# Down projection of a transformer layer as seven half-depth Strassen products with streamed weights

## Chip, cores and metric

The kernel runs on all 8 cores of one Trainium2 chip, each core with two of the 16 sequences. The metric is the device time of the slowest core in microseconds.

## Reference

One layer of a transformer, normalized after each part: local attention (16 heads of 64, windows of 128 that also look at the window before), then a gated feed-forward part with integer weights.

```python
x = _layernorm(x + _L0_attn_ref(x, W_qkv, W_out))
wg, wu, wd = w_gate / 127, w_up / 127, w_down / 127
gate = jnp.einsum('bsd,hd->bsh', x, wg)
up = jnp.einsum('bsd,hd->bsh', x, wu)
h = jax.nn.silu(gate) * up
x = _layernorm(x + jnp.einsum('bsh,dh->bsd', h, wd))
```

x is [16, 2048, 1024] and the hidden size is 3072. The change concerns the last product, `h` times `wd`.

## The kernel before

A core's 4096 tokens are worked in eight tiles of 512 (`NT`), numbered 0 to 7. Every engine's program is written out by hand, and semaphores tie them together. Two stages alternate.

- The gate/up stage of tile t: 24 chunks of 128 hidden units (`gate_up`, 16 matmuls each). Between chunks stand the q, k and v projections of tile t + 1 (`qkv`, 8 matmuls each). ScalarE takes the silu, VectorE multiplies it into `h_sb` (`h_mul`).
- The attention stage of tile t: eight steps p with scores, `pv` and, at three of them, the output projection `outp`. In each step TensorE also runs one piece of the down projection of tile t - 1 (`down`): 24 matmuls over the whole depth of 3072, for 128 tokens and 512 columns, with the weights `wd` resident in SBUF as bfloat16. VectorE adds the residual and takes statistics (`res_2`), then normalizes (`final`). SP stores the rows.

After the last tile its eight pieces run alone; the last piece is cut into two halves of 256 columns (`down_quarters`, `last_rows`).

GpSimd issues all loads from memory, and each converts from 4-byte numbers to 2-byte ones: `gu_load` (512 KB in SBUF for a chunk, a ring of three), `qk_load` (256 KB, a ring of three), `x16_load` (two halves of the next tile's input of 512 KB each) and `xt_load` (the rows for the residual). In the attention stage the order of these is fixed by the code:

```python
xt_load(4 * t + 1)
if nxt:
    x16_load(t + 1, 0)
    x16_load(t + 1, 1)
    for i in range(3):
        qk_load(t + 1, i)
xt_load(4 * t + 2)
xt_load(4 * t + 3)
```

They go to one software DMA queue, q0. SP issues the stores, the transposes and the rotations for the rotary embedding in the hardware queue, q1. The last tile has no next one and loads its gate and up weights into the places of `x16` and `wv` (`gx_load`).

## Time and profile before

| what | value |
|---|---|
| three runs | 1558.47, 1558.6 and 1558.83 us, median 1558.6 |
| span of the profiled execution (slowest core) | 1556.0 us |
| spans of the eight cores | 1551.5 to 1556.0 us |
| TensorE | busy 98% of the span, granted clock 0.998 |
| VectorE, ScalarE, GpSimd | busy 40%, 30% and 14% |
| read from memory | 316.81 MB a core |

The span is what the profile shows from the first to the last instruction of one execution. That execution's own time was not reported; the median of the three runs lies 2.6 us above its span. Busy shares are averages over stages with different limits, so the stages are read one by one below. A matmul's row counts some 0.16 us at its end in which the next has already begun.

### The profile page before, as it was taken

What the parts mean: (1) busy time and instruction counts of PE and PEld (TensorE: products, weight loads), DVE (VectorE), ACT (ScalarE), POOL (GpSimd) and SP (SyncE); (2) the same over time, 40 slices, a digit from 0 to 9 for tenths busy, and PEclk for the clock granted to TensorE, in tenths of its full rate; (3) what the DMA queues carried; (4) which work ended last, traced back from release to release, by engine and by line L of the source; (5) the groups of instructions that cost most, each with busy time, mean ns of one, the idle gap of its engine ahead of it and who ended that gap; (6) DMA issues with size and microseconds to landing.
All of it is one profiled execution on the core that took longest, in us unless ns stands there. A gap on an engine that the chain in (4) does not pass through costs nothing.

```text
span 1556.0 us, 24118 instructions; the slowest of 8 cores (1551.5 to 1556.0 us)
## 1 busy us (share of the span) xinstructions
PE 1524.3 (98%) x8888; PEld 725.9 (47%) x8888; DVE 623.9 (40%) x1041; ACT 462.8 (30%) x679; POOL 213.5 (14%) x398
## 2 busy tenths in 40 slices
PE   6899999999999999999999999999999999999998
PEld 2444445444454444544445444454445444455444
DVE  0663127423364323632247322572326623266213
ACT  1542233322333223332233322433224322233110
POOL 7002120011101111011110121101111011100100
PEclk9999999999999999999999999999999999999999
DMA  9998985498856989379883898748987489783911
GB/s 150 203 195 157 159 128 111 87 174 155 141 97 97 173 154 142 79 123 167 151 136 70 144 172 143 122 90 136 173 142 129 86 140 170 123 143 80 166 26 55
DMA packets 126531, 205.68 MB, mean 132 GB/s; under 512 B 56528, under 2 KB 64848, under 8 KB 126416
## 3 DMA queue, kind: packets, MB, share of 16 engines
q0 software_dynamic: 62624, 157.31, 64.4%
q1 hardware_dynamic: 63792, 46.82, 11.9%
q8 instruction: 73, 1.20, 0.3%
q14 instruction: 42, 0.34, 0.1%
HBM read 316.81 MB, written 16.78 MB: 214 GB/s over the span
## 4 chain that ended last, share of the span: by engine, by line
PE 95%; DMA 2%; ACT 1%; DVE 1%; issue 0%; POOL 0%; SPq 0%; DVEq 0%; ACTq 0%; POOLq 0%
PE sc L536 42%; PE dn L421 21%; PE dn L490 7%; PE dn L334 5%; PE pvb L334 5%; PE dn L341 3%; PE pvb L341 2%; PE sc L334 2%; PE sc L382 2%; PE pvb L401 2%; DMA wv<-wv_d 1%; DMA gu<-wgu_d 1%; PE sc L341 1%; DMA rotb<-qraw 0%; ACT wd L666 0%
## 5 line engine op out<-in xcount | busy, mean ns | idle before, releaser
L536 PE MATMUL sc<-y_fm,gu 128*128 128x512 bf16 (+1 forms) x2656 | 585.8, 376 | 1.9 <-DMA gu<-wgu_d 1.5
L536 PEld LDWEIGHTS sc<-y_fm,gu 128*128 128x128 bf16 x2656 | 258.5, 98 | 310.4 <-issue 2.8
L901 DVE TENSOR_TENSOR h_sb<-pt,sc 128x512 bf16<-128x512 bf16 x190 | 130.6, 688 | 622.3 <-PE sc L536 590.0
L421 PE MATMUL dn<-wd,h_sb 128*128 128x512 bf16 x1512 | 337.7, 379 | 0.0
L701 ACT ACTIVATE pt<-sc,consts 128x512 bf16<-128x512 f32 x190 | 130.6, 688 | 321.2 <-PE sc L536 321.1
L421 PEld LDWEIGHTS dn<-wd,h_sb 128*128 128x128 bf16 x1512 | 142.6, 98 | 169.7
L666 ACT ACTIVATE pt<-sc,consts 128x1024 f16<-128x1024 f32 x112 | 129.7, 1201 | 214.9 <-PE sc L382 214.9
L1044 POOL DMA_DIRECT2D gu<-wgu_d x165 | 87.7, 531 | 612.0 <-PE sc L536 571.9
L490 PE MATMUL dn<-wo,attn_fm 128*128 128x512 f16 x496 | 112.1, 379 | 0.0
L862 DVE SCALAR_TENSOR_TENSOR r<-dn,consts,y_tm 128x512 f32<-128x512 f32 x62 | 46.6, 751 | 107.7 <-PE dn L421 107.7
L805 DVE TENSOR_TENSOR pt<-pt,mask 128x1024 f16<-128x1024 f16 x112 | 74.6, 686 | 22.8 <-ACT pt L666 21.3
L1031 POOL DMA_DIRECT2D qk<-wqk_d x96 | 51.3, 538 | 214.4 <-PE sc L334 135.0
L334 PE MATMUL pvb<-x,qk 128*128 128x512 f16 x336 | 79.4, 379 | 0.0
L490 PEld LDWEIGHTS dn<-wo,attn_fm 128*128 128x128 f16 x496 | 48.5, 98 | 58.5 <-issue 1.1
L334 PE MATMUL dn<-x,qk 128*128 128x512 f16 x288 | 68.0, 379 | 0.0
L650 ACT CAST qraw<-pvb 128x512 f16<-128x512 f32 x47 | 27.7, 588 | 113.3 <-PE pvb L334 109.2
L650 ACT CAST qraw<-dn 128x512 f16<-128x512 f32 x46 | 27.0, 586 | 111.6 <-PE dn L334 111.6
L794 DVE TENSOR_TENSOR rotb<-rotb,cs 128x1024 f16<-128x1024 f16 x56 | 38.5, 688 | 43.6 <-DMA rotb<-qraw 43.6
L1025 POOL DMA_DIRECT2D xt<-x_tm x30 | 16.3, 555 | 260.9 <-DVE r L841 260.6
L334 PEld LDWEIGHTS pvb<-x,qk 128*128 128x128 f16 x336 | 32.9, 98 | 39.6
L844 DVE BATCH_NORM_STATS2 st<-r 128x6 f32<-128x512 f16 x64 | 44.4, 694 | 6.6
L382 PE MATMUL sc<-q_sb,k_sb 64*128 64x128 f16 x992 | 40.5, 218 | 5.3 <-DVE q_sb L796 5.3
(167 smaller groups left out, 1160.4 us busy)
## 6 DMA issues: line engine op xcount, KB each, us to landing
gu<-wgu_d POOLq DMA_DIRECT2D x165, 512.0 KB, 6.8
qk<-wqk_d POOLq DMA_DIRECT2D x96, 256.0 KB, 7.4
out_tm<-r SPq DMA_DIRECT2D x31, 512.0 KB, 3.5
rotb<-qraw SPq DMA_DIRECT2D x224, 64.0 KB, 5.6
xt<-x_tm POOLq DMA_DIRECT2D x30, 256.0 KB, 6.1
x<-x_fm POOLq DMA_DIRECT2D x14, 512.0 KB, 13.0
wd<-wgu_d POOLq DMA_DIRECT2D x12, 512.0 KB, 70.3
wd<-wd_d POOLq DMA_DIRECT2D x24, 256.0 KB, 10.8
```

What stands on the lines that cost most here:

```text
L334: mm = e.matmul(out=dst, lhsT=wt[:, dc * 128:(dc + 1) * 128], rhs=x_of(t, dc), start=(dc == 0), stop=(dc == DC - 1))
L341: mm = e.matmul(out=dst, lhsT=x_of(t, dc)[:, w * 128:(w + 1) * 128], rhs=wv[:, dc * 1024 + half * 512:dc * 1024 + (half + 1) * 512], start ...
L382: mm = e.matmul(out=sc[:, o0:o0 + 128], lhsT=k_sb[sub * 64:sub * 64 + 64, k0:k0 + 128], rhs=q_sb[sub * 64:sub * 64 + 64, q0:q0 + 128], sta ...
L421: mm = e.matmul(out=bank(D_BANK[p]), lhsT=h_sb[:, hc * TILE + w * 128:hc * TILE + (w + 1) * 128], rhs=wd[:, hc * 1024 + half * 512:hc * 10 ...
L490: mm = e.matmul(out=bank(o_bank(t, w, half)), lhsT=attn_fm[:, f * 128:(f + 1) * 128], rhs=wo[:, f * 1024 + half * 512:f * 1024 + (half + 1 ...
L536: mm = e.matmul(out=bank(b0 + part)[:, w0 * 128:w1 * 128], lhsT=wt[:, part * 1024 + dc * 128:part * 1024 + (dc + 1) * 128], rhs=y_fm[:, dc ...
L650: e.copy(out=raw_of(t, j)[:, (i % 2) * 512:(i % 2 + 1) * 512], in_=src).then_inc(G["qk_ev"], 1)
L666: e.activation(out=pt_of(t, u), in_=sc[:, sb0:sb0 + 1024], func=AF.Exp, bias=consts[:, 0:1], scale=consts[:, 5:6]).then_inc(G["exp"], 1)
L701: e.activation(out=a_sb[hc % 2], in_=bank(gu_bank(t, hc)), func=AF.Silu, scale=consts[:, 1:2]).then_inc(G["silu"], 1)
L805: e.tensor_tensor(out=p3, in0=p3, in1=maskb, op=ALU.min).then_inc(G["mask"], 1)
L901: e.tensor_tensor(out=h_sb[:, hc * TILE:(hc + 1) * TILE], in0=a_sb[hc % 2], in1=bank(gu_bank(t, hc) + 1), op=ALU.mult).then_inc(G["h"], 1)
L1044: e.dma_start(out=gu[r % 3][:], in_=wgu_d[n % HC]).then_inc(gu_ld[r % 3], 16)
```

## The change

Tile 0 keeps the eight pieces. From tile 1 on, the down projection of a tile is the Strassen scheme (in Winograd's form) over two halves of the tokens, of the depth and of the columns. That makes seven products of 256 tokens, a depth of 1536 and 512 columns. A product is 24 matmuls: two token groups of 128 with 12 each. It is cut into three parts of eight matmuls, four for each group, so the two groups' matmuls are interleaved by parts.

- Weights: four combinations of the weight quarters are made once, in tile 1, by VectorE (`weight_comb`), and stored to memory together with three raw quarters (`raw_stores`, 9 stores of 512 KB; `comb_stores`, 12). From then on every part's 512 KB of float16 is loaded by GpSimd into a ring of six places (`dw_load`), 21 loads a tile. The first six of a tile are issued between the last `gu` loads of the gate/up stage; the other 15 follow the parts that free their places.
- Sums: VectorE makes three sums of `h` quarters for each two chunks (`h_sums`) and one more in the attention stage (`h_sum_4`). The first three products accumulate in the same banks and are copied out each time by ScalarE (`down_copy`, 6 copies a tile). GpSimd adds the residual (`add_y`, 8 additions of 128x512). VectorE adds the other products (`down_sum`, 8).
- Statistics and normalization of a tile's rows go to the start of the next gate/up stage, for four rows at once. The output stores follow there.
- `wd`, `h`, `y`, gate and up weights become float16, and `h` is scaled in `h_mul`. After the last tile the seven products run alone, the last one group after the other.

```diff
+D_ORDER = [WB11, WT2, WT3, WT4, WT1, WB22, WB21]
+D_ORDER_END = [WB11, WT2, WT3, WT1, WT4, WB22, WB21]
+D_PARTS = 3
+D_UNITS = 7 * D_PARTS
+D_RING = 6
+END_ROWS = [2, 3, 0, 1]
...
+            def down_part(t, k, part, groups=(0, 1)):
+                which = d_order(t)[k]
+                n = D_UNITS * (t - 1) + D_PARTS * k + part
+                e.wait_ge(dw_ld[n % D_RING], 16 * (n // D_RING + 1))
+                for g in groups:
+                    if part == 0:
+                        down_ready(t, k, g)
+                    for j in range(4):
+                        mm = e.matmul(out=bank(down_bank(t, which, g)), lhsT=h_of(which, 4 * part + j, g),
+                                      rhs=dw_home[n % D_RING][:, j * 512:(j + 1) * 512],
...
-                    d_bank_free(t, p)
-                    down(prev, p, 0, HC)
+                        if p < 6:
+                            for part in range(D_PARTS):
+                                down_part(prev, p, part)
...
+            def dw_load(t, u):
+                n = D_UNITS * (t - 1) + u
...
+                    tb, ub = t - (u < D_RING), (u - D_RING) % D_UNITS
+                    k, part = ub // D_PARTS, ub % D_PARTS
+                    if part < D_PARTS - 1:
+                        e.wait_ge(G["d_part"], 14 * (tb - 1) + 2 * k + part + 1)
+                    else:
+                        e.wait_ge(G["d_mm"], d_base(tb) + 2 * k + 2)
+                which, part = d_order(t)[u // D_PARTS], u % D_PARTS
+                e.dma_start(out=dw_home[n % D_RING], in_=wstr_d[which, part]).then_inc(dw_ld[n % D_RING], 16)
...
+            def down_feed(t, k):
+                for part in range(D_PARTS):
+                    dw_load(t, D_RING + D_PARTS * k + part)
+                if k < 3:
+                    add_y(t, k, 0)
+                    add_y(t, k, 1)
...
                     for i in range(3):
                         qk_load(t + 1, i)
+                if t == 1:
+                    raw_stores()
+                else:
+                    for k in range(4):
+                        down_feed(t - 1, k)
                 xt_load(4 * t + 2)
+                if t > 1:
+                    down_feed(t - 1, 4)
                 xt_load(4 * t + 3)
...
                 for hc in range(HC - 3):
                     gu_load(24 * t + hc + 3)
+                    if t == 1 and hc in (5, 9, 13):
+                        comb_stores((hc - 5) // 4)
+                    if hc >= HC - 3 - D_RING:
+                        dw_load(t, hc - (HC - 3 - D_RING))
...
                     if nxt:
                         rotate(t + 1, j)
+                    if t > 1 and j in (1, 2):
+                        store(t - 1, 2 * j - 2)
+                        store(t - 1, 2 * j - 1)
```

Two places in the order of instructions carry the prediction. The first is GpSimd's queue in the attention stage of a tile from 2 to 6. `x` is `x16`, `wd<-wstr_d` is a weight load into the ring and `s_...` are semaphores. Before:

```order
L1044 DMA gu<-wgu_d 128x2048 [waits s_u_mm] x3
L1025 DMA xt<-x_tm 128x1024 [waits s_s_mm,s_r1]
L1011 DMA x<-x_fm 128x4x512 x2
L1031 DMA qk<-wqk_d 128x1024 [waits s_qk_mm] x3
L1025 DMA xt<-x_tm 128x1024 [waits s_r1] x2
```

In the changed kernel the same place reads:

```order
L1242 DMA gu<-wgu_d 128x2048 [waits s_u_mm] x3
L1223 DMA xt<-x_tm 128x1024 [waits s_s_mm,s_r1]
L1209 DMA x<-x_fm 128x4x512 x2
L1229 DMA qk<-wqk_d 128x1024 [waits s_qk_mm] x3
L1290 DMA wd<-wstr_d 128x2048 [waits s_d_part] x2
L1290 DMA wd<-wstr_d 128x2048 [waits s_d_mm]
L1302 TENSOR_TENSOR r_0<-wd,y_tm 128x512 [waits s_d_cp,s_out_st0]
L1302 TENSOR_TENSOR r_1<-wd,y_tm 128x512 [waits s_d_cp,s_out_st1]
```

The first three streamed weight loads (numbers 6 to 8 of the tile) stand behind the next tile's `x16` and `qk` loads, and the additions stand between one product's loads and the next's.

The second place is TensorE in the same stage, steps 1 and 2. Before:

```order
L401 MATMUL pvb<-vhat,pt 128x65 [waits s_mask]
L401 MATMUL pvb<-vhat,pt 128x65 x15
L382 MATMUL sc<-q_sb,k_sb 128x128 x16
L421 MATMUL dn<-wd,h_sb 128x512 x24
...
L421 MATMUL dn<-wd,h_sb 128x512 [waits s_r2]
L421 MATMUL dn<-wd,h_sb 128x512 x23
```

In the changed kernel, step 2:

```order
L451 MATMUL pvb<-vhat,pt 128x65 [waits s_mask]
L451 MATMUL pvb<-vhat,pt 128x65 x15
L432 MATMUL sc<-q_sb,k_sb 128x128 x16
L508 MATMUL dn<-wd,h_sb 128x512 [waits s_dw_ld0,s_d_cp]
L508 MATMUL dn<-wd,h_sb 128x512 x3
L508 MATMUL dn<-wd,h_sb 128x512 [waits s_d_cp]
L508 MATMUL dn<-wd,h_sb 128x512 x3
L508 MATMUL dn<-wd,h_sb 128x512 [waits s_dw_ld1]
L508 MATMUL dn<-wd,h_sb 128x512 x7
L508 MATMUL dn<-wd,h_sb 128x512 [waits s_dw_ld2]
L508 MATMUL dn<-wd,h_sb 128x512 x7
```

A block of 24 that waited for a free bank at most is now three parts, each of which waits for its own weight load (`s_dw_ld`), and the first part of each group for ScalarE's copy (`s_d_cp`). This product is number 2, and its loads are numbers 6 to 8.

## Rows read from the trace of the kernel before

**Rows 1.** The page: busy time by engine, and the chain that ended last.

```profile
PE 1524.3 (98%) x8888; PEld 725.9 (47%) x8888; DVE 623.9 (40%) x1041; ACT 462.8 (30%) x679; POOL 213.5 (14%) x398
...
PE 95%; DMA 2%; ACT 1%; DVE 1%; issue 0%; POOL 0%; SPq 0%; DVEq 0%; ACTq 0%; POOLq 0%
```

**Rows 2.** Timeline of TensorE, attention stage of tile 3: start, length, line, operands, count.

```profile
607.30 5.35 PE L421 MATMUL dn<-wd,h_sb 128*128 128x512 bf16 x24
612.49 0.65 PE L401 MATMUL pvb<-vhat,pt 128*128 128x65 f16 x16
...
613.63 5.35 PE L421 MATMUL dn<-wd,h_sb 128*128 128x512 bf16 x24
...
661.30 1.89 PE L334 MATMUL sc<-x,qk 128*128 128x512 f16 x8
...
707.09 3.62 PE L536 MATMUL sc<-y_fm,gu 128*128 128x512 bf16 x16
```

**Rows 3.** Timeline of GpSimd in the same tile: when it issued its loads.

```profile
600.83 0.53 POOL L1044 DMA_DIRECT2D gu<-wgu_d  x1 [3.13 <-PE sc L382]
...
601.91 1.51 POOL L1011 DMA_DIRECT2D x<-x_fm  x2
603.39 1.64 POOL L1031 DMA_DIRECT2D qk<-wqk_d  x3
...
697.43 0.53 POOL L1044 DMA_DIRECT2D gu<-wgu_d  x1 [2.91 <-PE sc L536]
```

**Rows 4.** Issue to landing: the two x16 loads, then the three qk loads.

```profile
DMA to landing us min/median/max: 11.5/13.4/15.2
...
DMA to landing us min/median/max: 16.5/17.0/18.0
```

**Rows 5.** Windows of that stage: busy by engine, granted clock, DMA share, GB/s.

```profile
604.00:623.00 19.00, 19.00 (x170) 10.02 (x169) 12.13 (x21) 8.32 (x9) 1.03 (x2) 1.00 1.11 169
624.00:628.00 4.00, 4.00 (x21) 1.81 (x19) 2.00 (x4) 0.00 (x0) 0.00 (x0) 1.00 0.00 0
```

**Rows 6.** SP's store in that stage; DMA queue, 1530 to 1536: packets, MB, share.

```profile
617.52 0.34 SPq L1155 DMA_DIRECT2D out_tm<-r  x1
...
q1 hardware_dynamic: 144, 0.52, 21.3%
```

**Rows 7.** Gate/up stage: queue 390 to 410; window; `gu` landing 720 to 745; queue 745 to 765.

```profile
q0 software_dynamic: 785, 2.63, 81.1%
...
700.00:745.00 45.00, 45.00 (x210) 20.41 (x209) 13.27 (x20) 10.29 (x16) 9.03 (x17) 1.00 1.02 173
...
DMA to landing us min/median/max: 6.3/7.0/8.0
...
q0 software_dynamic: 688, 2.33, 75.1%
```

**Rows 8.** TensorE's first and last work; VectorE's last; a window after the last matmul.

```profile
13.39 1.01 PE L356 MATMUL pvb<-wv,x 128*128 128x512 f16 x2 [13.39 <-DMA wv<-wv_d]
...
16.76 0.61 PE L356 MATMUL pvb<-wv,x 128*128 128x512 f16 x2
...
1546.52 2.78 PE L432 MATMUL sc<-wd,h_sb 128*128 128x256 bf16 x24
...
1549.41 0.48 DVE L883 SCALAR_TENSOR_TENSOR r<-sc,consts,y_tm 128x256 f32<-128x256 f32 x1 [1.60 <-PE sc L432]
...
1551.96 1.00 DVE L894 TENSOR_SCALAR r<-r,ag,rs 128x512 f32<-128x512 f32 x2 [1.17 <-ACT rs L693]
...
1553.00:1555.00 2.00, 0.00 (x0) 0.00 (x0) 0.00 (x0) 0.00 (x0) 0.00 (x0) 0.50 0.69 262
```

**Rows 9.** Groups by line: line, engine, operands, count, busy us, mean ns.

```profile
L862 DVE SCALAR_TENSOR_TENSOR r<-dn,consts,y_tm 128x512 f32<-128x512 f32 x62 | 46.6, 751 | 107.7 <-PE dn L421 107.7
L866 DVE BATCH_NORM_STATS2 st<-r 128x6 f32<-128x512 f32 x62 | 43.0, 694 | 6.4
L650 ACT CAST qraw<-pvb 128x512 f16<-128x512 f32 x47 | 27.7, 588 | 113.3 <-PE pvb L334 109.2 <-DVE k_sb L796 4.0
```

More of the change, by code:

```diff
@@ L9 @@
 F16 = mybir.dt.float16
-BF16 = mybir.dt.bfloat16
 I32 = mybir.dt.int32
@@ new lines, in down_bank @@
+            def down_bank(t, which, g):
+                if t < NT - 1 or which in (WB11, WT2, WT3):
+                    return 6 + g
+                return {WT1: 2, WT4: 0, WB22: 2, WB21: 4}[which] + g
+            def down_part(t, k, part, groups=(0, 1)):
+                which = d_order(t)[k]
+                n = D_UNITS * (t - 1) + D_PARTS * k + part
[6 more added lines that the diff above has]
+                                      rhs=dw_home[n % D_RING][:, j * 512:(j + 1) * 512],
+                                      start=(part == 0 and j == 0 and which not in (WT2, WT3, WB22)),
+                                      stop=(part == D_PARTS - 1 and j == 3), skip_group_check=True)
+                    if part == D_PARTS - 1:
+                        mm.then_inc(G["d_mm"], 1)
+                    elif g == groups[-1]:
+                        mm.then_inc(G["d_part"], 1)
@@ L982, in on_vector @@
                 res_1(t, 2, 1)
-                if nxt:
-                    final(t - 1, 3)
+                if t == 1:
+                    final(0, 3)
                 y_norm(t, 2)
@@ L1064, in on_gpsimd @@
+            def down_feed(t, k):
+                for part in range(D_PARTS):
+                    dw_load(t, D_RING + D_PARTS * k + part)
+                if k < 3:
+                    add_y(t, k, 0)
+                    add_y(t, k, 1)
             for k in range(2):
@@ L1118, in on_gpsimd @@
                             gu_load(24 * t + hc)
+                        if hc >= HC - D_RING:
+                            dw_load(t, hc - HC + D_RING)
+                    for k in range(5):
+                        down_feed(t, k)
                     break
```

461 lines of the change are left out of this document (309 added, 152 removed).

## Prediction

> **What bounds the kernel now.** I read the page first. TensorE is busy for 98% of the span and makes up 95% of the chain that ended last; everything else is below 2% [rows 1]. So time can only be won by giving TensorE fewer instructions, and it is lost wherever TensorE is made to wait. Next I read TensorE's timeline where the change works, the attention stage of a tile: the eight down pieces of the tile before stand between scores and `pv`, back to back, with no idle time [rows 2]. Then I read GpSimd's timeline for the same stage, and the landing times, because the change puts a stream of transfers there [rows 3, 4].
>
> **What is removed.** 24 down matmuls are one block: from 607.30 to the next instruction at 612.49 are 5.19 us, 0.216 us each [rows 2]. A tile has eight such blocks before and seven products of 24 after (two groups of 12 each). Over tiles 1 to 7 that is 7 x 24 = 168 matmuls; the last tile's 48 half-width matmuls count as the 24 that they are worth. Gain: 168 x 0.216 = **36.3 us**. Float16 for bfloat16 is worth nothing either way: eight float16 ones take 1.89 us, and with 16 more at 0.216 that is the 5.35 us of 24 bfloat16 ones, so both go at one pace [rows 2].
>
> **What the products wait for.** Their weights are no longer resident: 21 loads of 512 KB a tile through a ring of six. Six are fetched in the gate/up stage and cover products 0 and 1. Product 2 needs load 6, which is issued when product 0's first part has gone, and that is behind this on GpSimd's queue: one `gu` load, one `xt` load, both `x16` loads and three `qk` loads for the next tile, as the instruction order in the section on the change shows. Before, these are issued from 600.83 to 605.03 [rows 3]. The longer ones land in the order of issue, each once the one ahead of it is through: `x16` at 601.9 + 11.5 = 613.4 and 602.6 + 15.2 = 617.8, `qk` from 603.4 + 16.5 = 619.9 to 604.5 + 18.0 = 622.5 [rows 3, 4]. The DMA engines are full from 604 to 623 and empty from 624 on [rows 5]. Nothing before waits for these transfers; they are wanted at 661.30 [rows 2]. After, load 6 queues behind them, while TensorE wants it where product 2 starts, 613.6 [rows 2] (product 0 and 1 have the length of the two blocks that they replace).
>
> What does a load of 512 KB cost? Before's only float16 load from memory, a table of 256 KB, runs among others and gives no price. Below: a plain store of 512 KB took 21.3% of 6 us = 1.28 us of all 16 engines [rows 6]. Above: a `gu` load of the same size in SBUF, but twice the bytes read, 81.1% of 20 us for 2.63 MB, so 3.2 us for 0.524 MB [rows 7]. I take 1.6, half of the cast load, since the bytes read are half and it lies near the store. The output store issued at 617.52, which shared the engines, moves to the gate/up stage [rows 6], minus 1.3 us. Load 6 lands at 622.5 + 1.6 - 1.3 = 622.8, and TensorE waits 622.8 - 613.6 = **9.2 us** (8.9 to 12.1 by the bounds). Loads 7 and 8 follow 1.6 us apart, faster than the 1.73 us of eight matmuls, so product 2 then runs. Loads 9 to 11 are behind them and land by 630, when product 3 starts; later loads meet empty engines. So there is one wait a tile. It occurs in the attention stages of tiles 2 to 6; tile 7 has no next tile to load for, and tile 1 still runs the old blocks from resident weights.
>
> After such a wait the clock has to be counted. At the end of before, TensorE stops at 1549.3 and the granted clock is 0.50, its 1.2 GHz level, from 1553; at the start, after 13.39 us without work, the first eight matmuls took 3.37 us (13.39 to 16.76) where eight take 1.73 elsewhere [rows 8]. I charge the difference, 1.6 us, once per wait (0 to 1.6). The Trainium skill, "TensorE: Matmul & The Clock Gate", section "HAM oscillation — how this bites in real kernels", tells of a kernel in which every wait for a load of the next operand made the array start again at the low clock. By that rule the 1.6 us come five times, without it not at all, and the sum is 8 us less.
> Five tiles: 5 x (9.2 + 1.6) = **54 us** lost.
>
> **The gate/up stage.** Here the DMA engines have no room: from 700 to 745 they are 102% busy by the sum of both queues, `gu` loads land 7.0 us after issue [rows 7]. A load issued at 697.43 is wanted at 707.09, so 2.7 us are to spare [rows 2, 3]. Four output stores (5.1 us of all engines) move into its first third for tiles 2 to 6. The spare time takes 2.7 of them; I charge 2 us a tile, **10 us** (0 to 5.1 a tile). Six weight loads come into its last third, where q0 is 75.1% busy [rows 7]: 9.6 us against 12 us free in 48, so 0 (with the upper price 19 against 12, 7 us a tile). Tile 1 also stores the weight combinations, 12 x 1.28 = 15.4 us: the first eight fall into the full stretch (10.2 - 2.7 = 7.5), the last four and the six loads nearly fit (1.5). I charge **9 us** (0 to 15.4). The nine stores of raw weights follow the next tile's loads in tile 1's attention stage, where the engines then are empty [rows 5]: 0.
>
> **Work beside it.** ScalarE's six copies a tile (near L650's 588 ns, rows 9) end before `pv` and scores (1.1 us, rows 2) are over. VectorE loses 8 sums of 751 ns, 8 statistics of 694 and 4 normalizations in the attention stage [rows 9] and gets 8 sums and one subtraction of 3072 columns (at most 4.5 us at the sums' pace); the rest moves to the gate/up stage, where it is idle two thirds of the time [rows 7]. There it also gets 18 sums of halves of `h` a tile, at most 0.75 each. With half of that cover gone nothing would wait; I charge 0. GpSimd's eight additions a tile of 128x512 have no row: VectorE's take 0.75 [rows 9]; four in a row must end before the next product, 6 us later, so up to 1.5 us each cost nothing. At 3 us each the second half of the output projection would start some 4.7 us late (12 + 0.75 - 6.3 - 1.73), in six tiles.
>
> **The end.** Today 6.7 us lie between TensorE's last matmul (1549.3) and the span's end; the last sum starts at 1549.41, the final normalization 2.55 us later [rows 8]. After, both rows 0 and 1 come from the last product, row 1's half 2.6 us after row 0's, but VectorE does row 0 first: the 2.55 us grow by a sum of 0.75 for 0.48 and two statistics of 0.69 for one of half the width (1 us more) to 3.8, and with the step before and 1.0 for the normalization to 4.9 us [rows 8, 9]. Row 1 starts 2.3 us late and its chain is 1.2 longer: **3.4 us** (1 to 5).
>
> **Sum.** 1556.0 - 36.3 + 54 + 10 + 9 + 3.4 = 1596.1 us of span. The three runs' median lies 2.6 above the profiled span, so **1598 us**.
>
> **Rivals.** (1) *Load 6 does not wait for its turn*: if transfers in one queue shared the engines, it would land some 7 us after issue like a `gu` load [rows 7], in time. Then 36.3 are won and 22.4 lost: 1545 us, or 1526 if the gate/up stage holds as well. This is the case on the other side; it decides when load 6 lands before some 616.5, a wait of 3 us a tile (5 x 2.8 + 22.4 = 36.4). Against it speak five transfers that landed in order of issue; for it, that the two `x16` loads are slow, 4.4 us from the one to the other against 3.2 for a `gu` load of the size, so they may not fill the engines. (2) *A weight load costs as much as a cast load*, 3.2 us: then products 2 to 5 run at the pace of their 15 loads (48 us against 28 from 613.6 on), 20 us a tile instead of 9.2: so with tile 7's 8 us 1558.6 - 36.3 + 108 + 22.4 = 1653. The store's 1.28 speaks against it. (3) *GpSimd's additions are late*, 3 us each: 6 x 4.7 = 28 more, 1626. The Trainium skill, "GPSIMD Engine Reference", section "Elementwise — side-by-side cycle accounting", has additions there at 1.96 times VectorE's time, an estimate of 1.5 us here, which would leave the sum alone.
>
> **Chances.** One wait of 7 to 13 us a tile with part of the smaller losses, 1575 to 1625: 0.72. (1) 0.18, of which 0.03 within 0.2%; (2) 0.06; (3) 0.04. From no change a measurement of this kernel can tell about 0.2%, 3 us. Faster 0.15, same 0.03, slower 0.82. The range 1538 to 1630 takes the first case, (3) and the upper part of (1); the first case alone gives 1575 to 1625.
>
> **What would show it.** Right: in tiles 2 to 6 TensorE idles once, ahead of product 2, on a weight load, 9 us, with a granted clock below 1 behind it; in tile 7 not. 168 fewer matmuls, at 0.216. Small idle stretches on `gu` in tile 1 from the fifth chunk on. Wrong: load 6 landing some 7 us after issue while `x16` is under way (then rival 1), or weight loads over 2.5 us apart in a full queue (rival 2).

## The result and the profile after

The changed kernel takes 1667.7 us in the profiled execution; against the kernel before on the same chip the ratio is **1.069 (1.058 to 1.079)**, slower. (All times here are of executions in which both dies ran alike; the median of all six, 1696 us, is not.) The forecast was 1598 us, at most 1630. The direction and the main mechanism held, the size did not.

The page of the changed kernel answers to [rows 1]: TensorE's busy time is up by 16 us although it has fewer matmuls, and it no longer fills the chain that ended last; transfers are 18% of it.

```profile
PE 1540.5 (92%) x8696; PEld 714.7 (43%) x8696; DVE 734.4 (44%) x1183; ACT 476.9 (29%) x685; POOL 370.9 (22%) x622
...
HBM read 393.84 MB, written 27.79 MB: 253 GB/s over the span
...
PE 73%; DMA 18%; issue 3%; POOL 2%; DVE 2%; ACT 1%; SPq 0%; DVEq 0%; POOLq 0%; ACTq 0%
```

The spans now differ from core to core, 1640.0 to 1666.0 us, where before they lay within 4.5. I read core 7, the fastest, first (1553.3 before, 1640.0 after), since core 0, which sets the time, has a disturbance of its own (below). TensorE's waits on core 7, in sum, times and longest:

```profile
PE dn L508 <- DMA wd<-wstr_d: 48.0, 5, 10.4
PE sc L614 <- DMA gu<-wgu_d: 28.2, 23, 6.1
PE pvb L406 <- DMA wv<-wv_d: 12.0, 1, 12.0
PE dn L568 <- DMA attn_fm<-attn_tm: 9.2, 2, 6.4
PE dn L568 <- DVE wd L1006: 6.9, 6, 1.1
...
PE dn L568 <- DVE r L1006: 2.5, 3, 1.4
```

The `wv` wait is the start's, as before. The others are new in this form (before, core 7 had one wait of 0.7 us on `gu`): the streamed weights (L508 is `down_part`), the gate/up weights, the transposed attention output `attn_fm` for the output projection (L568, `outp`), and VectorE's sums that free the banks for it. Where they sit shows a table of stages: a stage runs from the first scores matmul (attention) or the first gate/up matmul to the next one in TensorE's timeline. The forecast is the prediction's own terms.

| stage, core 7, us | before | forecast | after | after - forecast |
|---|---|---|---|---|
| start and tile 0 | 217.5 | 217.5 | 216.6 | -0.9 |
| tile 1, attention and gate/up | 189.9 | 198.9 | 211.9 | +13.0 |
| attention, tiles 2 to 6 | 387.0 | 415.1 | 428.3 | +13.2 |
| gate/up, tiles 2 to 6 | 561.6 | 571.6 | 578.1 | +6.5 |
| attention, tile 7 | 65.5 | 60.3 | 75.9 | +15.6 |
| gate/up, tile 7 | 83.4 | 83.4 | 83.4 | 0 |
| end | 48.3 | 46.5 | 45.7 | -0.8 |

That is 46.6 us more than forecast. The step from core 7 to core 0, 26.0 us (2.7 before), makes up the rest of 1666.0 against 1596.1.

TensorE's timeline of tile 3 on core 7, to be laid beside [rows 2], shows the forecast wait and one more:

```profile
642.59 0.62 PE L432 MATMUL sc<-q_sb,k_sb 64*128 64x128 f16 x16
652.65 7.14 PE L508 MATMUL dn<-wd,h_sb 128*128 128x512 f16 x24 [9.44 <-DMA wd<-wstr_d]
659.62 0.65 PE L451 MATMUL pvb<-vhat,pt 128*128 128x65 f16 x16
660.21 0.62 PE L432 MATMUL sc<-q_sb,k_sb 64*128 64x128 f16 x16
660.76 5.35 PE L508 MATMUL dn<-wd,h_sb 128*128 128x512 f16 x24
667.25 3.61 PE L568 MATMUL dn<-wo,attn_fm 128*128 128x512 f16 x16 [1.14 <-DVE wd L1006]
```

Product 2 waits 9.44 us for load 6, and its 24 matmuls then take 7.14 us at a granted clock of 0.74 in the mean, instead of the 5.35 of the next product at 1.00. The DMA engines were full meanwhile (the last two numbers of a window are their share and GB/s, the one before them the granted clock), as in [rows 5]:

```profile
639.00:651.00 12.00, 4.21 (x47) 2.33 (x45) 6.21 (x7) 3.55 (x5) 4.10 (x6) 0.79 1.14 200
651.00:660.00 9.00, 7.35 (x37) 3.15 (x38) 0.00 (x0) 0.66 (x2) 1.10 (x2) 0.70 1.04 326
660.00:670.00 10.00, 8.86 (x62) 4.17 (x59) 7.29 (x7) 2.82 (x3) 6.59 (x8) 1.00 0.72 250
```

Issue to landing of loads 6, 7 and 8 (shortest, median, longest):

```profile
DMA to landing us min/median/max: 17.7/18.6/18.9
```

Issued at 634.75, 635.27 and 636.38, they landed in this order some 1.4 us apart, the first at 652.4.

What the second wait comes from stands in the same stretch on GpSimd and VectorE:

```profile
660.76 0.69 DVE L944 TENSOR_TENSOR attn_tm<-pvb,recb 128x512 f16<-128x512 f32 x1 [0.17 <-DVE recb L929]
660.87 4.49 POOL L1302 TENSOR_TENSOR wd<-wd,y_tm 128x512 f32<-128x512 f32 x4
662.01 4.50 DVE L924 TENSOR_TENSOR pt<-pt,mask 128x1024 f16<-128x1024 f16 x2 [0.56 <-ACT pt L758]
...
666.43 1.27 DVE L1006 TENSOR_TENSOR wd<-wd,dn 128x512 f32<-128x512 f32 x2
```

While GpSimd's four additions run (4.49 us), two masks take VectorE 4.50 us (0.69 each where no addition runs), and the sums behind them end after product 3. It is so in the whole trace of core 7: of the 112 masks with this name 17 overlap an addition, and these take 1.7 to 3.9 us, the other 95 at most 0.69.

Tile 7 has a wait that was not forecast, and TensorE's block behind it takes 6.24 us for 3.61, up to 1489 at a granted clock of 0.50, the lower of its two levels:

```profile
1483.83 6.24 PE L568 MATMUL dn<-wo,attn_fm 128*128 128x512 f16 x16 [6.39 <-DMA attn_fm<-attn_tm]
```

The transfers that end it are two transposes issued by SP at 1464.9 and 1467.7 (`turn_attn`; I call them turning transfers). By the landing times of that stretch they took 15.3 us, beside the weight and gx loads; one that is issued at 1490.15, just after the last load has landed, takes 2.4:

```profile
attn_fm<-attn_tm SPq DMA_TRANSPOSE x2, 15.3
```

```profile
attn_fm<-attn_tm SPq DMA_TRANSPOSE x1, 2.4
```

The trace of before had this already. A turning transfer of tile 3, issued at 608.96 beside the x16 and qk loads, landed 11.5 us later:

```profile
attn_fm<-attn_tm SPq DMA_TRANSPOSE x1, 11.5
```

Nothing waited for it there, but the second one of that row group, landing at 622.87, was wanted at 625.15.

### The profile page after: what moved, and what is told of

It reads as the page before. It is cut to its first block, busy times and chain, and to the rows that moved or that the text cites. A ratio compares the mean times of both kernels' runs of the same rounds, so it can differ in the third digit from the quotient of the medians.

```text
span 1666.0 us, 24680 instructions; the slowest of 8 cores (1640.0 to 1666.0 us)
## 1 busy us (share of the span) xinstructions
PE 1540.5 (92%) x8696; PEld 714.7 (43%) x8696; DVE 734.4 (44%) x1183; ACT 476.9 (29%) x685; POOL 370.9 (22%) x622
## 4 chain that ended last, share of the span: by engine, by line
PE 73%; DMA 18%; issue 3%; POOL 2%; DVE 2%; ACT 1%; SPq 0%; DVEq 0%; POOLq 0%; ACTq 0%
PE sc L614 35%; PE dn L508 9%; DMA gu<-wgu_d 9%; PE dn L568 7%; DMA wd<-wstr_d 6%; PE dn L384 4%; PE pvb L384 4%; PE dn L391 2%; PE pvb L391 2%; PE sc L384 2%; DMA attn_fm<-attn_tm 2%; PE dn L466 2%; POOL wd L1302 1%; PE pvb L451 1%; PE sc L432 1%
## 5 line engine op out<-in xcount | busy, mean ns | idle before, releaser
L614 PE MATMUL sc<-y_fm,gu 128*128 128x512 f16 (+1 forms) x2656 | 600.6, 382 | 22.4 <-DMA gu<-wgu_d 22.1
L614 PEld LDWEIGHTS sc<-y_fm,gu 128*128 128x128 f16 x2656 | 260.0, 99 | 345.8 <-issue 69.2
L1085 DVE SCALAR_TENSOR_TENSOR h_sb<-sc,consts,pt 128x512 f16<-128x512 f32 x190 | 142.5, 751 | 534.4 <-PE sc L614 508.6
L813 ACT ACTIVATE pt<-sc,consts 128x512 f16<-128x512 f32 x190 | 130.4, 687 | 351.4 <-PE sc L614 350.9
L508 PE MATMUL dn<-wd,h_sb 128*128 128x512 f16 x624 | 156.5, 409 | 49.4 <-DMA wd<-wstr_d 49.4
L568 PE MATMUL dn<-wo,attn_fm 128*128 128x512 f16 x496 | 117.1, 391 | 20.3 <-DMA attn_fm<-attn_tm 11.4
L508 PEld LDWEIGHTS dn<-wd,h_sb 128*128 128x128 f16 x624 | 61.4, 103 | 129.9 <-issue 77.4
L1290 POOL DMA_DIRECT2D wd<-wstr_d x147 | 78.9, 539 | 170.3 <-PE dn L508 157.6
L924 DVE TENSOR_TENSOR pt<-pt,mask 128x1024 f16<-128x1024 f16 x112 | 104.0, 955 | 23.5 <-ACT pt L758 23.4
L508 PE MATMUL dn<-wd 128*128 128x512 f16 x456 | 105.4, 388 | 1.5 <-DMA wd<-wstr_d 1.5
L568 PEld LDWEIGHTS dn<-wo,attn_fm 128*128 128x128 f16 x496 | 48.3, 100 | 87.0 <-issue 40.7
L384 PE MATMUL dn<-x,qk 128*128 128x512 f16 x288 | 68.8, 382 | 0.0
L508 PEld LDWEIGHTS dn<-wd 128*128 128x128 f16 x456 | 43.6, 99 | 56.1 <-issue 13.3
L742 ACT CAST qraw<-dn 128x512 f16<-128x512 f32 x46 | 26.9, 585 | 114.4 <-PE dn L384 114.4
## 6 DMA issues: line engine op xcount, KB each, us to landing
x<-x_fm POOLq DMA_DIRECT2D x14, 512.0 KB, 13.3
```

Of the source, the lines that this page charges most:

```text
L384: mm = e.matmul(out=dst, lhsT=wt[:, dc * 128:(dc + 1) * 128], rhs=x_of(t, dc), start=(dc == 0), stop=(dc == DC - 1))
L508: mm = e.matmul(out=bank(down_bank(t, which, g)), lhsT=h_of(which, 4 * part + j, g), rhs=dw_home[n % D_RING][:, j * 512:(j + 1) * 512], st ...
L568: mm = e.matmul(out=bank(o_bank(t, w, half)), lhsT=attn_fm[:, f * 128:(f + 1) * 128], rhs=wo[:, f * 1024 + half * 512:f * 1024 + (half + 1 ...
L614: mm = e.matmul(out=bank(b0 + part)[:, w0 * 128:w1 * 128], lhsT=wt[:, part * 1024 + dc * 128:part * 1024 + (dc + 1) * 128], rhs=y_fm[:, dc ...
L742: e.copy(out=raw_of(t, j)[:, (i % 2) * 512:(i % 2 + 1) * 512], in_=src).then_inc(G["qk_ev"], 1)
L813: e.activation(out=a_sb[hc % 2], in_=bank(gu_bank(t, hc)), func=AF.Silu, scale=consts[:, 1:2]).then_inc(G["silu"], 1)
```

## The experiments

**Loads first.** The cause of the main wait, by order alone.

```diff
-                if nxt:
+                if t == 1:
                     x16_load(t + 1, 0)
                     x16_load(t + 1, 1)
...
-                if t == 1:
                     raw_stores()
                 else:
-                    for k in range(4):
-                        down_feed(t - 1, k)
+                    down_feed(t - 1, 0)
+                    down_feed(t - 1, 1)
+                    x16_load(t + 1, 0)
+                    down_feed(t - 1, 2)
+                    x16_load(t + 1, 1)
+                    down_feed(t - 1, 3)
+                    qk_load(t + 1, 0)
                 xt_load(4 * t + 2)
                 if t > 1:
                     down_feed(t - 1, 4)
+                    qk_load(t + 1, 1)
+                    qk_load(t + 1, 2)
```

> Edit: in tiles 2 to 6 GpSimd issues the weight loads of products 2 and 3 (loads 6 to 11) ahead of the next tile's x16 loads; the two x16 loads and three qk loads then follow one by one behind the loads of products 4 to 6. Theory (the order of issue: load 6 is late because about 19 us of x16 and qk transfers are in the engines ahead of it): load 6 lands some 6 us after its issue, the wait ahead of product 2 (8.5 to 10.4 us a tile) falls to under 1 us, its 24 matmuls take 5.35 us again instead of 7.1, and the time falls by 5 x (9.6 + 1.7) = 56 us, to about 1612 us. Rival (a weight load is slow by itself, as a cast load is): the load still lands 12 us or more after its issue and the time stays above 1655 us. Second rival (the wait only moves): x16 or qk is now late, TensorE idles 5 us or more a tile ahead of the next tile's projections, and less than half of the 56 us is won.

Measured: 1647.3 us, ratio 1.057 (1.054 to 1.059), some 20 us less where 56 were expected. The wait ahead of product 2 is gone in all five tiles, so the order of issue was its cause. But the attention stages of tiles 2 to 6 went only from 428.3 to 410.0 us on core 7, since waits came up that I had not expected there. Core 7's waits on the two transfers (48.0 and 9.2 us with the change as it is), and the output projection blocks of tile 3:

```profile
PE dn L568 <- DMA attn_fm<-attn_tm: 38.9, 9, 9.0
...
PE dn L508 <- DMA wd<-wstr_d: 3.0, 4, 1.3
...
651.32 3.61 PE L568 MATMUL dn<-wo,attn_fm 128*128 128x512 f16 x16 [1.14 <-DVE wd L1006]
...
673.16 6.10 PE L568 MATMUL dn<-wo,attn_fm 128*128 128x512 f16 x16 [5.57 <-DMA attn_fm<-attn_tm]
```

`attn_fm` is turned by SP's transposes, which go to another queue. Loads issued ahead of them in GpSimd's queue delay them all the same: the second rival's form, at a place it had not named.

**Additions on VectorE.** What the additions on GpSimd cost.

```diff
+                    if t > 1 and 1 <= p <= 3:
+                        add_y(e, t - 1, p - 1, 0)
+                        add_y(e, t - 1, p - 1, 1)
...
-                if k < 3:
-                    add_y(t, k, 0)
-                    add_y(t, k, 1)
+                if k < 3 and t == NT - 1:
+                    add_y(e, t, k, 0)
+                    add_y(e, t, k, 1)
```

> Edit: in tiles 2 to 7 the six y additions of a tile are made by VectorE, behind the masks, and not by GpSimd. Theory (a GpSimd addition holds up VectorE's float16 operations for as long as it runs; the sums that free the banks for the output projection are late by that): the mask operations that take 1.7 to 3.9 us now take 0.69 as the others do, the wait of 1.15 us ahead of the first output projection block in tiles 2 to 7 goes, and the attention stages of tiles 2 to 6 become about 1.2 us shorter, some 7 us in all. Rival (the 1.15 us are the plain length of the sum behind the last matmul of product 3): the wait stays at 1.1 us or more and the stages are within 0.5 us of what they were, or longer, since VectorE has 4 us more work a tile.

VectorE at the same place of tile 3, core 7:

```profile
677.00 0.69 DVE L938 TENSOR_TENSOR pt<-pt,mask 128x1024 f16<-128x1024 f16 x1 [0.56 <-ACT pt L772]
678.09 0.69 DVE L938 TENSOR_TENSOR pt<-pt,mask 128x1024 f16<-128x1024 f16 x1 [0.40 <-ACT pt L772]
678.70 2.49 DVE L744 TENSOR_TENSOR wd<-wd,y_tm 128x512 f32<-128x512 f32 x4
681.11 1.28 DVE L1020 TENSOR_TENSOR wd<-wd,dn 128x512 f32<-128x512 f32 x2
```

The masks are back at 0.69 us each, so the additions were what held them up. But the four additions now stand ahead of the sums, and the wait ahead of `outp` is still 0.84 us (1.14). The attention stages of tiles 2 to 6 sum to 428.3 us on core 5 and 433.4 on core 7, with the change as it is to 431.7 and 428.3: the mechanism was right, a gain does not show, and what the additions cost by themselves stays open. (The whole time, one execution of 1689.8 us with a granted clock of 0.95 to 0.96 on every core, decides nothing.)

**Tile 7, gx later.**

```diff
                     for k in range(1, 4):
                         down_feed(t - 1, k)
-                        gx_load(2 + k)
-                    e.wait_ge(G["at_turn1"], 16 * (3 * (t - 1) + 1))
-                    gx_load(6)
...
                     e.wait_ge(G["at_turn1"], 16 * (3 * (t - 1) + 2))
-                    gx_load(7)
+                    for i in range(3, 6):
+                        gx_load(i)
                     xt_load(4 * t + 3)
                     e.wait_ge(G["at_turn1"], 16 * (3 * (t - 1) + 3))
-                    gx_load(8)
+                    for i in range(6, 9):
+                        gx_load(i)
```

> Edit: in tile 7 the six gate/up loads that have homes of their own (gx) are issued behind the weight loads and behind the turning transfers of the second row group, not among them. Theory (the two turning transfers of attn_fm that took 15 us are behind four gx and nine weight loads in the DMA engines): they land within 7 us of their issue, the wait of 6.4 us ahead of the second output projection block falls to under 1 us and its 16 matmuls take 3.6 us instead of 6.2; tile 7's attention stage becomes 9 us shorter. Rival (they are late because VectorE normalizes late): landing and wait stay as they are, within 1 us. A loss is possible where a gx load is then late in the gate/up stage of tile 7, which has no idle time now.

Tile 7's output projection blocks on core 5 (there its attention stage took 78.1 us with the change as it is):

```profile
1480.24 3.61 PE L568 MATMUL dn<-wo,attn_fm 128*128 128x512 f16 x16 [1.14 <-DVE wd L1006]
1496.65 3.61 PE L568 MATMUL dn<-wo,attn_fm 128*128 128x512 f16 x16
1512.01 5.87 PE L568 MATMUL sc<-wo,attn_fm 128*128 128x512 f16 x16 [6.33 <-DMA attn_fm<-attn_tm]
```

The second block's wait is gone, and the third has it instead: its turning transfers now meet the three gx loads. The stage took 73.1 us there, 5 us less and not the 9 expected. The cause is shown; this cure only moved it.

**Combination stores early.**

```diff
                     raw_stores()
+                    for j in range(D_PARTS):
+                        comb_stores(j)
...
-                    if t == 1 and hc in (5, 9, 13):
-                        comb_stores((hc - 5) // 4)
```

> Edit: in tile 1 the twelve stores of weight combinations are issued in the attention stage, behind the nine stores of raw weights, and not in the gate/up stage; what they store there is the raw weights, so the products that read them compute other values. Theory (these 12 x 1.3 us or more of transfers in the full gate/up stage delay the gu loads): the idle time of tile 1's gate/up stage, 10 to 15 us, falls to 3 us or less, and the stage from 131 us to about 115. Rival (it is the six weight loads and the turning transfers of the next tile that fill the engines there): the idle time stays above 8 us.

This kernel stores raw weights in place of the combinations, so it is good for reading times only. Tile 1's gate/up stage on core 7 fell from 131.4 to 113.6 us, with 1.1 idle: the twelve stores were nearly all of its loss. In the attention stage, where they went, they cost 8.4 us, by a wait of 7.48 us ahead of the second `outp`, again on `attn_fm`.

**Output stores late.**

```diff
-                    if t > 1 and 1 <= hc <= WPT:
-                        final(t - 1, hc - 1)
+                    if t > 1 and 9 <= hc < 9 + WPT:
+                        final(t - 1, hc - 9)
```

> Edit: the four output stores of the tile before (and the normalizations that they wait for) move from chunks 1 to 5 of the gate/up stage of tiles 2 to 6 to chunks 9 to 13. Theory (in the first third the DMA engines are full, and the four stores there make the gu loads late): the idle time on gu in these stages, 1.7 to 3.4 us each, falls to under 0.5 us, and the stages from 114.5 to 116.6 us to 112.3 to 113. Rival (the stage has too much to load as a whole): the idle time only moves to the later chunks and stays above 1.5 us.

The rival held: gate/up stages of tiles 2 to 6 on core 7 took 114.4 to 115.7 us, with 1.6 to 2.7 idle each (1.7 to 3.4), and the waits moved to the later chunks (tile 3's stood at 745 to 768 us and now stand at 787 to 818). The stores are not at a wrong place; there is too much in the stage.

**Combination stores one a chunk.**

```diff
-                    if t == 1 and hc in (5, 9, 13):
-                        comb_stores((hc - 5) // 4)
+                    if t == 1 and 1 <= hc <= 12:
+                        comb_store((hc - 1) // 4, (hc - 1) % 4)
```

> Edit: in tile 1's gate/up stage the twelve stores of weight combinations are issued one a chunk in chunks 1 to 12, each when its combination is computed, in place of four at a time at chunks 5, 9 and 13. Theory (bursts: four stores in a row ahead of one gu load take up its lead of about 3 us): the single wait of 6.1 us and the low clock behind it go, idle time falls from 13 to 15 us to about 7. Rival (amount: the stage has some 10 us or more of transfers too many, wherever they stand): idle time stays above 10 us.

The rival held again: 13.3 us idle on core 7, 12.5 on core 6. Tile 1's stage became 4 to 7 us shorter (127.6 on both): the single long wait went, and with it the low clock behind it (granted clock of the stage on core 7 1.00, with the change as it is 0.97).

**Turning transfers ahead of x16 and qk.**

```diff
                     down_feed(t - 1, 2)
-                    x16_load(t + 1, 1)
                     down_feed(t - 1, 3)
-                    qk_load(t + 1, 0)
                 xt_load(4 * t + 2)
                 if t > 1:
                     down_feed(t - 1, 4)
-                    qk_load(t + 1, 1)
-                    qk_load(t + 1, 2)
+                    e.wait_ge(G["at_turn1"], 16 * (3 * (t - 1) + 2))
+                    x16_load(t + 1, 1)
+                    for i in range(3):
+                        qk_load(t + 1, i)
```

> Edit: as in the first kernel of this row, but of the next tile's loads only the first x16 load is issued among the weight loads; the second and the three qk loads wait until the turning transfers of attn_fm of the second row group have landed. Theory (what is issued ahead of a transfer in any queue delays it; the turning transfers of the second row group, issued by SP, took 12 to 15 us behind x16 and weight loads): both waits are gone, ahead of product 2 and ahead of the second output projection block (5.6 us and 2.5 us of low clock there); the attention stages of tiles 2 to 6 take 74 to 76 us (85.5 as the change has it, 82.3 in the first kernel), 50 to 55 us less in all than the change. Rival (the engines have too little time for all of it before the projections): a wait of 4 us or more a tile moves on, to the first x or qk load of the next tile's projections or to a turning transfer of the third row group.

Both held in part. Tiles 2 and 6 came down to 74.3 and 75.9 us on core 7; in tiles 3 to 5 waits of 2.0 to 7.1 us stood ahead of the second and third `outp`. The third's turning transfers now come right behind the x16 and qk loads that had been put off. (The whole time, one execution of 1661.3 us in which cores 6 and 7 ran from 1090 to 1240 us at a granted clock of 0.81 or less, decides nothing.)

**All together.** The edits of *turning transfers first*, additions on VectorE (between normalization and masks), one gx load early and the rest behind, output stores late, combination stores one a chunk.

> Edit: all of these together: weight loads first and the turning transfers ahead of x16 and qk loads, the additions of tiles 2 to 7 on VectorE between the normalization and the masks, the gx loads of tile 7 behind the turning transfers but for one, the output stores in chunks 9 to 13, the stores of combinations one a chunk. Theory (the loss is the sum of these waits, and without them the 36 us of fewer matmuls remain): attention stages of tiles 2 to 6 some 73 us, gate/up stages 112.5 to 113, tile 1's gate/up stage 120 to 125, tile 7's attention stage 66 to 68, in sum 1540 to 1560 us, from 1 per cent faster than the kernel before to no change. Rival (there is a loss that is in none of these waits): over 1575 us.

Measured: 1608.2 us at best, ratio 1.036 (1.030 to 1.042). The rival: what was expected of each place did not add up. Core 7's waits:

```profile
PE sc L614 <- DMA gu<-wgu_d: 23.9, 21, 2.7
PE dn L568 <- DVE r L1020: 15.8, 4, 6.9
...
PE dn L568 <- DMA attn_fm<-attn_tm: 13.3, 6, 4.1
...
PE dn L508 <- DMA wd<-wstr_d: 1.4, 4, 0.5
```

The second line, read further back, is the third's kin. VectorE around 485 us:

```profile
484.69 0.69 DVE L958 TENSOR_TENSOR attn_tm<-pvb,recb 128x512 f16<-128x512 f32 x1 [5.50 <-DMA attn_fm<-attn_tm]
485.29 1.27 DVE L1020 TENSOR_TENSOR r<-r,dn 128x512 f32<-128x512 f32 x2
```

The normalization had waited 5.50 us for a turning transfer, and the sum that TensorE waited for stood behind it. So it is in three of the four waits of that line, 14.5 of its 15.8 us.

**Order, spread further.**

```diff
                     x16_load(t + 1, 1)
-                    for i in range(3):
-                        qk_load(t + 1, i)
                 xt_load(4 * t + 3)
+                if t > 1:
+                    e.wait_ge(G["at_turn1"], 16 * (3 * (t - 1) + 3))
+                    for i in range(3):
+                        qk_load(t + 1, i)
```

> Edit: as in the kernel with all edits together, but the next tile's loads are spread further: the second x16 load alone between the turning transfers of the second and the third row group, the three qk loads behind those of the third; in tile 7 one gx load there and four behind the third. Theory (a turning transfer is late by what was issued ahead of it; the remaining waits ahead of the third output projection block, 2.5 to 7 us, came from the x16 and three qk loads ahead of the third group's transfers): these waits fall to under 1 us, the attention stages of tiles 2 to 6 take 74 to 77 us (75 to 83 with all edits) and tile 7's 70 (75). Rival (the engines are short of time as a whole): a wait of 2 us or more stays somewhere in most of these stages.

1594.3 us, one execution. Attention stages of tiles 2 to 6 are 382.0 us on core 7, for the first time below the 387.0 of before, 73.3 to 76.3 each on core 3. The theory held in most of them and not in all (tile 5's took 83.9 on core 7), nor in tile 7: its stage took 75.3 on core 6 and not 70, with waits of 3.9 and 3.1 us on `attn_fm`.

**Half the bytes.** The same, and most gate/up weights read as float16 once they have been copied.

```diff
+                for hc in STAGE.get(t, [[], []])[part]:
+                    e.dma_start(out=wgu16_d[hc], in_=wgu_d[hc]).then_inc(G["g16"], 16)
```

> Edit: the kernel before this one in the row, and beside it 20 of the 24 gate/up weight chunks are written once as float16 to memory, by transfers from memory to memory (8 in tile 1's attention stage, 3 in each of tiles 2 to 5), and loaded from there from then on, half the bytes read. Theory (amount: the DMA engines have too much to carry in the gate/up stages and in the first half of the attention stages, and order can't mend that): tile 1's gate/up stage falls from 127 to 130 us to 115 to 120, the gate/up stages of tiles 2 to 6 to 112.3 to 113, attention stages 73 to 75, in sum 1540 to 1560 us. Rival (a float16 load of 512 KB takes the engines as long as a cast load, so bytes read don't count): nothing gained in the gate/up stages, and the 20 extra transfers of some 3 us make it slower than the kernel before this one, 1605 us or more.

1602.8 and 1607.2 us, no better, where 1540 to 1560 were expected. But the two halves of the theory come apart in the trace. Where the copies are done and used, in tile 6, the gate/up stage takes 112.5 us on core 1 with 0.1 idle, and the engines are 75% busy. The second window is the same stage of the change as it is (core 7): 2.1 us idle, engines 97% busy.

```profile
1263.30:1375.80 112.50, 112.43 (x521) 50.66 (x519) 42.49 (x71) 28.82 (x45) 21.11 (x40) 1.00 0.75 195
```

```profile
1320.00:1434.90 114.90, 112.81 (x521) 50.56 (x519) 42.40 (x70) 28.90 (x45) 21.47 (x40) 1.00 0.97 190
```

Where the copies are made, they stand ahead of a turning transfer: four waits on `y_fm` sum to 21.7 us on core 7, the longest at the head of tile 1's gate/up stage:

```profile
307.74 5.18 PE L619 MATMUL sc<-y_fm,gu 128*128 128x512 f16 x16 [8.24 <-DMA y_fm<-y_tm]
```

**Stored in tile 0.** Cheaper copies, from where the weights lie.

```diff
+                if hc + 4 in STORED:
+                    stage_store(hc + 4)
                 if hc < 12:
+                    if hc in STORED:
+                        e.wait_ge(G[f"g0_st{hc}"], 16)
                     wd_load(2 * hc)
                     wd_load(2 * hc + 1)
```

> Edit: the order of i_order, and 14 gate/up chunks kept in memory as float16: eight stored from where they lie in tile 0 (chunks 4 to 11, one a chunk of tile 0's gate/up stage), three copied from memory to memory in each of tiles 2 and 3 once the turned y of the third row group has landed; later tiles load these. Theory (amount; and in h_staged the copies themselves stood ahead of turning transfers of attn_fm and y_fm, 6 to 9 us in tile 1 and 2 to 7 in tiles 2 to 5): the waits on y_fm at the head of the gate/up stages go, tile 1's gate/up stage takes 113 to 118 us, those of tiles 2 to 6 112.5 to 114, tile 1's attention stage 80; in sum 1555 to 1570 us. Rival (a store in tile 0's gate/up stage delays the down weights or gu loads there): tile 0's gate/up stage, 104 us, grows by 3 us or more, or tile 1's waits for down weights, and the sum stays above 1575.

Measured: 1593.3 us at best, ratio 1.025 (1.022 to 1.028). Tile 1's gate/up stage is 120.7 us (core 7), but tile 0's grew by 12 us, by one wait of 10.1 us for a gu load behind the eight stores: the rival.

**Stored, and two orders more.**

```diff
                                 down_part(prev, 6, 0)
+                                down_part(prev, 6, 1)
...
-                    down_part(prev, 6, 1)
-                    transp(t, 3)
                     down_part(prev, 6, 2)
+                    transp(t, 3)
...
+                    if t > 1 and p in (3, 5):
+                        down_sum(t - 1, p, 0)
+                        down_sum(t - 1, p, 1)
                     mask_p(t, 2 * p)
```

> Edit: the kernel before this one in the row, and beside it two steps of order on the engines: VectorE makes the sums of products 3 and 5 ahead of the masks and not behind them (an output projection block waits for them), and in tile 7 two parts of the last product stand ahead of the third output projection block and one behind, in place of one and two. Theory (these waits, 0.9 us a tile and 1.3 to 3 us three times in tile 7, are order alone): some 5 to 8 us less than the kernel before this one, 1550 to 1562 us, even with the kernel before or just faster. Rival (the masks are then late for pv): a wait of 0.7 us or more ahead of pv takes the place of the one ahead of the output projection, and nothing is won.

Ratio 1.024 (1.023 to 1.026): the attention stages of tiles 2 to 6 are 373.5 us on core 7 (375 in the kernel ahead of it), tile 7's 68.8 (67.3). No gain that a measurement shows; in tile 7 a wait of 3.1 us stands ahead of the last `outp`, where it was 1.35.

**Spread over tile 0 and tile 1.**

```diff
-                    wd_load(2 * hc)
-                    wd_load(2 * hc + 1)
+                for i in range(24):
+                    if i - i // 8 == hc:
...
+                        wd_load(i)
...
```

> Edit: the kernel before this one in the row, with two transfers moved to where the DMA engines had room: tile 0's 24 loads of down weights spread over 22 chunks and not 12, and tile 1's nine stores of raw weights behind the turning transfers of the second row group. Theory (the 10 us wait in tile 0's gate/up stage and the 2 to 3 us in tile 1's attention stage came from transfers ahead of a gu load and of a turning transfer): tile 0's gate/up stage 104 to 106 us again (115 to 117), tile 1's attention stage 78 (80 to 82), 14 us less in all than the kernel before this one, 1578 to 1584 us, still 1.3 per cent or more behind the kernel before the change: the transfers take the whole gain. Rival (the engines are full over tile 0 as well, wherever the loads stand): the wait of 8 us or more only moves to tile 1's first down block, or to a later gu load.

1576.8 and 1584.0 us, with 1556.7 to 1558.6 for the kernel before: still 1.2 to 1.7% behind, as expected. Tile 0's gate/up stage is 108.0 us on core 7 (116.4), so most of that loss was order. Tile 1's attention stage stayed at 82.0: the raw stores, now behind the second row group's turning transfers, no longer delay the first's (a wait of 2.8 us ahead of the first `outp`) but the third's (2.6 us ahead of the third). The spans by core:

```profile
core 3: 1572.9 us, clock 0.994
...
core 6: 1554.0 us, clock 0.995
```

Core 6, at 1554.0, is where every core was before; which cores are the slowest changes from run to run. No kernel tried beats the one before.

## Why the prediction was wrong

**What held.** The matmuls: 192 fewer instructions (168 and the 24 by which the last tile's halves shrink), 24 of them in 5.35 us as forecast. The wait of product 2: 48.0 us in five tiles, 9.6 each, for the 9.2 forecast; tile 7 has none of it. The cause of the wait, load 6's place in the queue: *loads first* took it away. The price of a load: loads 6 to 8 landed 1.4 us apart, for 1.6. The low clock behind the wait: product 2's five blocks took 6.67 to 7.32 us and not 5.35, 1.7 us each, for 1.6. By the rule cited there from the Trainium skill ("TensorE: Matmul & The Clock Gate", "HAM oscillation — how this bites in real kernels") it comes after every such wait; this trace agrees. The end cost 2.6 us more than its matmuls gave, for 3.4. Rival (1) did not come: load 6 landed 17.7 us after its issue and not some 7. Nor did (2), which wanted loads over 2.5 us apart.

**The step that failed** first is the one that counted a transfer only where TensorE waits for that transfer itself: "tile 7 has no next tile to load for" is right, and yet the streamed loads made another transfer late there. In the other stages a term of the sum was too small or put at nothing. By stages, as far over the forecast as the table has it:

- *Tile 7, 15.6 us.* The stream runs on beside the gx loads, and the turning transfers of `attn_fm`, which I had left out, took 15.3 us. TensorE waited 6.4 us, ran the next block at the low clock (2.6 us), and three more waits of 1.2 to 1.4 us stand behind it, on masks, exponentials and a sum, one of them again with a slow block (1.3 us); one of 1.15 us, on a sum, stands ahead of it. *Tile 7, gx later* shows the first: without the gx loads ahead, that wait went.
- *Tile 1, 13.0 us.* The amount was wrong, not the place. I let the last four combination stores and the six weight loads "nearly fit" (1.5 us; the waits after them sum to 4.6) and took spare time off the others (7.5 us; the waits after them sum to 10.5). The gate/up stage had 15.0 us of idle time (131.50 less 116.46) with the engines 97% busy, for 15.4 us of stores, and 4.1 us more of low clock and the like:

```profile
297.10:428.60 131.50, 116.46 (x523) 51.02 (x523) 50.23 (x71) 28.40 (x43) 30.22 (x52) 0.97 0.97 198
```

  *Combination stores early* gives 17.8 back in that stage. The attention stage lost 3.0, of which 2.8 are a wait for a turning transfer beside the raw stores, which I had at 0; with these moved behind it (*spread over tile 0 and tile 1*) that wait went.
- *Gate/up stages of tiles 2 to 6, 6.5 us.* Again the amount: 2 us a tile were charged for the output stores, and the stages became 3.3 us longer each, 1.7 to 3.4 of it idle time. On core 7 all these waits stand in the first half of the stage, behind the stores. The six weight loads, charged 0, come in the last third, and there is no wait there; though my sum for them was wrong (a third of 112.3 us is 37 and not 48, so 9 us were free and not 12).
- *Attention stages of tiles 2 to 6, 13.2 us.* Of these 2.0 are load 6 (48.0 for 46.0) and 0.6 the clock; about 8 are other waits (56.0 idle in all, less 48.0), 6.6 of them ahead of `outp` on VectorE's sums. The step was "GpSimd's eight additions ... up to 1.5 us each cost nothing". They take 1.12 us each, so rival (3), late at 3 us each, did not come; what I had put at nothing is that they stop VectorE, as the 17 long masks show. This is stated in the Trainium skill, "SBUF — State Buffer", "SBUF: two separate sides": GpSimd and certain VectorE operations exclude each other for a whole instruction. The 4.50 us for two masks agree with it. Moving the additions to VectorE left 0.84 us of the wait, so the 1.14 us a tile are at most their price here, and how much of them is theirs is not shown. The remaining 2.6 us are spread in pieces too small to name.

**The slowest core, 23.3 us.** I took the cores as alike. On core 0 the granted clock is 0.81 or less from 360 to 515 us, between the two levels, also where TensorE is never idle. Core 1 has the same stretch, the other six have not. Cores 0, 1 and 7:

```profile
480.00:510.00 30.00, 30.00 (x224) 14.55 (x223) 17.76 (x33) 9.68 (x12) 2.64 (x5) 0.81 0.55 130
480.00:510.00 30.00, 30.00 (x210) 14.14 (x209) 17.32 (x31) 7.38 (x8) 1.58 (x3) 0.81 0.48 100
480.00:510.00 30.00, 29.71 (x211) 14.64 (x210) 19.78 (x35) 9.34 (x15) 2.11 (x4) 1.00 0.57 89
```

Tile 1's gate/up stage and tile 2's attention stage, which hold this stretch, are together 16.7 us longer than on core 7, with less idle time (18.1 us for 25.9). Another 4.2 us are tile 7's attention stage, where the wait on `attn_fm` is 8.6 us for 6.4. The stretch begins behind a wait of 5.4 us for a gu load, but core 7's wait of 6.1 us at the same place has none behind it. In the next execution the slowest core is another (core 3, 1670.1 us), so it is not the core's. What brings it on is left open.

**Where the 36 us went.** Core 7 lost 123.0 us (86.7 and the 36.3 won): 48.0 to the stream's place in the queue, 8.6 to the low clock behind it, and 66 to the rest, most of it other transfers that came late. Order gives the first two back and some more: *order, spread further* has the attention stages of tiles 2 to 6 at 382.0 us, 5 below those of before, and *stored, and two orders more* at 373.5, though still 12.5 above what the fewer matmuls alone would give (387.0 - 26.0). What order did not give back is that the stream fills what time the DMA engines had left, with 77 MB more read and 11 MB more written a core: in *half the bytes*, tile 6's gate/up stage, with the engines 75% busy, lost only 0.1 us on core 1. Whether a kernel that reads all weights at half the bytes from the start would win was not tried: the copies need the same full engines.

## What to carry over

In these runs a transfer cost whoever was next on the DMA engines, in any queue. Before streaming weights, add up the engines' busy share stage by stage, and then list every small transfer (turns, rotations) that TensorE waits for, with the time it has and what will stand ahead of it. Order is worth trying first, but it helps only as far as there is room: a wait that moves to the next transfer each time it is cured says that there is little. A trace of the old kernel can show the weak place: a small transfer that is already slow beside others and has little time to spare. An idle engine is not free either: look at what it shares with the engine beside it.

## What was unexpected in the hardware

- An addition of 128x512 on GpSimd (1.12 us) stops VectorE's masks, which read and write SBUF: 4.50 us for two of 0.69. The normalization at 660.76, with an input in PSUM, overlapped the same additions and took its 0.69, as all 18 that overlap an addition do.
- A transposing transfer in SP's queue took 2.4 us alone and 15.3 us beside loads in GpSimd's queue: here a queue of its own was no way past.
- A wait is not always followed by the low clock, as tile 1's gate/up stage shows (3.61 us is the block's time at the full clock):

```profile
346.56 6.55 PE L614 MATMUL sc<-y_fm,gu 128*128 128x512 f16 x16 [6.12 <-DMA gu<-wgu_d]
371.50 3.61 PE L614 MATMUL sc<-y_fm,gu 128*128 128x512 f16 x16 [2.85 <-DMA gu<-wgu_d]
```
